# The first V blocks of an encoder layer, made by quarters of the contraction with partial sums in SBUF

### What is the reference?

```python
q = (x @ Wq.T + bq).reshape(b, s, h, dh) * cos(rot)
k = (x @ Wk.T + bk).reshape(b, s, h, dh) * sin(rot)
v = (x @ Wv.T + bv).reshape(b, s, h, dh)
scores = einsum('bshd,bthd->bhst', q, k) / sqrt(dh) * spiral_weight[None, :, None, None]
out = einsum('bhst,bthd->bshd', softmax(scores), v).reshape(b, s, d)
x = layernorm(x + out @ Wo.T + bo)
x = layernorm(x + gelu(x @ proj1.T + proj1_bias) @ proj2.T + proj2_bias)
```

### Which lines change?

V of chunks 0 and 1 of Wv for the core's own eight blocks (16 blocks) is computed first, in four passes over one quarter of the contraction each. A pass leaves 16 partial results in the eight PSUM banks in turn, and VectorE adds each to a float32 sum in SBUF (all of X, 16 sums), the bias with the first. The last pass writes V. The loads are put in the order of these passes, both bias rows are loaded at the start, and chunk 1 of Wv gets its own place. K and Q of head 0 and blocks 8 to 11 of chunk 0 follow. Of the V jobs in the heads eight fall away: heads 1, 2 and 4 to 7 carry nine jobs and head 3 eight, where each had ten. The PSUM banks of the jobs come from a table, and head 3's norm step moves from 12 to 13.

```diff
+V_SEQ = ([(0, b) for b in range(8)] + [(1, b) for b in range(8)]
+         + [(0, b) for b in range(8, 16)] + [(1, b) for b in range(8, 16)]
+         + [(c, b) for c in (2, 3) for b in range(16)])
+V_POS = {cb: n for n, cb in enumerate(V_SEQ)}
+V_JOBS = [4, 3, 3, 2, 3, 3, 3, 3, 4, 4, 4, 4, 4, 0, 0, 0]
 def jobs(h):
-    return 10 if h < 13 else 7 if h == 13 else 5 if h == 14 else 0
+    return 6 + V_JOBS[h] if h < 13 else 7 if h == 13 else 5 if h == 14 else 0
...
-    return "v", None, 12 + 4 * h + j - 6
+    return ("v",) + V_SEQ[20 + sum(V_JOBS[:h]) + j - 6]
...
+        wv1 = [H[:, 55296 + i * 2048:57344 + i * 2048] for i in range(4)]
+        part = [X[:, i * 1024:(i + 1) * 1024].bitcast(F32) for i in range(16)]
...
-            e.wait_ge(s_x[1], 16)
             load_bv(0)
-            e.wait_ge(d_v, 12)
             load_bv(1)
+            e.wait_ge(d_v, 18)
...
-            load(wk[0], wkt[0], s_wk[0])
             for g in range(4):
                 load(H[:, half(g, 2048)], xtc[g], s_x[g])
                 load(wslab[2 + g], wvc[g], s_wv[g])
+                load(H[:, half(4 + g, 2048)], xtc[4 + g], s_x[4 + g])
+                load(wv1[g], wvc[4 + g], s_wv1[g])
+            load(wk[0], wkt[0], s_wk[0])
             load(wslab[1], wqt[0], s_wq)
...
-                if h % 4 == 1 and h < 12:
-                    e.wait_ge(pe_v, 4 * h + 12)
+                if h == 1:
+                    e.wait_ge(pe_v, 24)
                     for g in range(4):
-                        load(wslab[2 + g], wvc[h + 3 + g], s_wv[g])
+                        load(wslab[2 + g], wvc[8 + g], s_wv[g])
+                if h == 9:
+                    e.wait_ge(pe_v, 48)
+                    for g in range(4):
+                        load(wslab[2 + g], wvc[12 + g], s_wv[g])
...
-                t.wait_ge(s_x[g], 16)
-                if g == 0:
-                    t.wait_ge(s_wk[0], 16)
-                for i in range(4 * g, 4 * g + 4):
-                    ins = k_mm(0, 0, i, 0)
-                if g == 3:
-                    ins.then_inc(pe_k, 1)
-                t.wait_ge(s_wv[g], 16)
-                for b in range(4):
+                for a in range(16):
+                    c, blk = V_SEQ[a]
+                    if a == 0:
+                        t.wait_ge(s_x[g], 16)
+                        t.wait_ge(s_wv[g], 16)
+                    if a == 4:
+                        t.wait_ge(s_x[4 + g], 16)
+                    if a == 8:
+                        t.wait_ge(s_wv1[g], 16)
+                    if g == 3 and a >= 8:
+                        t.wait_ge(d_v, a - 7)
+                    elif g > 0 or a >= 8:
+                        t.wait_ge(d_part, 16 * g + a - 7)
                     for i in range(4 * g, 4 * g + 4):
-                        ins = v_mm(b, i, 2 + b)
-                    if g == 3:
-                        ins.then_inc(pe_v, 1)
-            t.wait_ge(s_wq, 16)
-            for i in range(16):
-                ins = q_mm(0, i, 1)
-            ins.then_inc(pe_q, 1)
-            for g in range(4):
-                t.wait_ge(s_x[4 + g], 16)
-                for i in range(4 * g, 4 * g + 4):
-                    ins = k_mm(0, 1, i, 6)
-                if g == 3:
-                    ins.then_inc(pe_k, 1)
-                for i in range(4 * g, 4 * g + 4):
-                    ins = q_mm(1, i, 7)
-                if g == 3:
-                    ins.then_inc(pe_q, 1)
-                for b, to in ((4, 0), (5, 2), (6, 3), (7, 1)):
-                    if g == 0:
-                        if to == 0:
-                            t.wait_ge(a_k, 1)
-                        elif to == 1:
-                            t.wait_ge(a_q, 1)
-                        else:
-                            t.wait_ge(d_v, to - 1)
-                    for i in range(4 * g, 4 * g + 4):
-                        ins = v_mm(b, i, to)
-                    if g == 3:
-                        ins.then_inc(pe_v, 1)
+                        ins = v_mm(c, blk, i, a % 8, 4 * g, 4 * g + 4)
+                    ins.then_inc(pe_v if g == 3 else pe_part, 1)
...
+            t.wait_ge(s_wk[0], 16)
             t.wait_ge(d_v, 9)
-            v_job(10, 5)
+            k_job(0, 0)
             t.wait_ge(d_v, 10)
-            k_job(3, 4)
+            k_job(1, 1)
+            t.wait_ge(s_wq, 16)
             t.wait_ge(d_v, 11)
+            q_job(0, 2)
+            t.wait_ge(d_v, 12)
+            q_job(1, 3)
+            t.wait_ge(d_v, 15)
+            k_job(2, 6)
+            t.wait_ge(d_v, 13)
+            v_job(8, 4)
+            t.wait_ge(d_v, 14)
+            v_job(9, 5)
+            t.wait_ge(d_v, 17)
+            v_job(10, 4)
+            t.wait_ge(d_v, 16)
+            k_job(3, 7)
+            t.wait_ge(d_v, 18)
             v_job(11, 5, 0, 11)
...
+            a.wait_ge(d_v, 16)
             k_out(0, 0)
+            k_out(0, 1)
+            k_square(0, 0)
             q_out(0, 0)
-            k_out(0, 1)
             q_out(0, 1)
-            k_square(0, 0)
             q_square(0, 0, 2)
...
-            for m in range(12):
-                v_out(m, ((2, 3, 4, 5), (0, 2, 3, 1), (5, 4, 5, 5))[m // 4][m % 4])
-                if m == 10:
+            for g in range(4):
+                v.drain()
+                for a in range(16):
+                    c, blk = V_SEQ[a]
+                    if g < 3:
+                        v.wait_ge(pe_part, 16 * g + a + 1)
+                    else:
+                        v.wait_ge(pe_v, a + 1)
+                    if g == 0 and a % 8 == 0:
+                        v.wait_ge(s_bv[c], 16)
+                    if g < 3:
+                        v.tensor_add(part[a], bank[a % 8],
+                                     bv_bc[c] if g == 0 else part[a]).then_inc(d_part, 1)
+                    else:
+                        v.tensor_add(v_blk(c, blk), bank[a % 8], part[a]).then_inc(d_v, 1)
+            for blk in range(8, 12):
+                v_out(0, blk, 4 + blk % 2)
+                if blk == 10:
```

More of the change, by code:

```diff
@@ L51, in job @@
         return "q", h + 1, j - 4
-    return "v", None, 12 + 4 * h + j - 6
+    return ("v",) + V_SEQ[20 + sum(V_JOBS[:h]) + j - 6]
 def job_ends(h, j):
     if h < 13:
-        return (16 * j + 15) // 10
+        return (16 * j + 15) // jobs(h)
     return (16 * j + 15) // 8 if j < 6 else 15
 def begun(h, tc):
-    n = 10 * tc if h < 13 else 8 * tc if h == 14 or tc < 12 else 48 + 4 * tc
+    n = jobs(h) * tc if h < 13 else 8 * tc if h == 14 or tc < 12 else 48 + 4 * tc
     return min(n, 16 * jobs(h))
+JOBS = [(h, j) for h in range(16) for j in range(jobs(h))]
+JOB_BANK = {job(h, j): 6 + n % 2 for n, (h, j) in enumerate(JOBS)}
 def norm_step(h):
-    return 13 if h == 13 else 12
+    return 13 if h in (3, 13) else 12
 def turn(h, tc):
@@ L203, in build @@
         s_wv = [sem(f"s_wv{i}") for i in range(4)]
+        s_wv1 = [sem(f"s_wv1{i}") for i in range(4)]
         s_w = [sem(f"s_w{i}") for i in range(NRING)]
@@ L215, in build @@
         pe_k, pe_q, pe_v = sem("pe_k"), sem("pe_q"), sem("pe_v")
+        pe_part, d_part = sem("pe_part"), sem("d_part")
         pe_nsum, pe_nall = sem("pe_nsum"), sem("pe_nall")
@@ L272, in _ @@
             for i in range(33):
-                if i == 8:
-                    e.wait_ge(d_v, 16)
+                if i == 5:
+                    e.wait_ge(d_v, 24)
                     load_bv(2)
@@ L358, in _ @@
                 load(wslab[2 + g], wvc[g], s_wv[g])
+                load(H[:, half(4 + g, 2048)], xtc[4 + g], s_x[4 + g])
+                load(wv1[g], wvc[4 + g], s_wv1[g])
+            load(wk[0], wkt[0], s_wk[0])
             load(wslab[1], wqt[0], s_wq)
-            for i in range(4, 16):
+            for i in range(8, 16):
                 load(H[:, half(i, 2048)], xtc[i], s_x[i])
@@ L439, in q_mm, with v_mm @@
                                 start=(i == 0), stop=(i == 15))
-            def v_mm(blk, i, b):
+            def v_mm(c, blk, i, b, i0=0, i1=16):
+                w = wv1[i // 4] if c == 1 else wslab[2 + i // 4]
                 return t.matmul(bank[b], x_t(blk // 4, i)[:, half(blk % 4, 128)],
-                                wslab[2 + i // 4][:, half(i % 4, 512)],
-                                start=(i == 0), stop=(i == 15))
+                                w[:, half(i % 4, 512)],
+                                start=(i == i0), stop=(i == i1 - 1))
             def norm_sums(h, dst):
@@ L511, in k_job, with q_job @@
                 ins.then_inc(pe_k, 1)
+            def q_job(c, b):
+                for i in range(16):
+                    ins = q_mm(c, i, b)
+                ins.then_inc(pe_q, 1)
             def v_job(blk, b, i0=0, i1=16):
                 for i in range(i0, i1):
-                    ins = v_mm(blk, i, b)
+                    ins = v_mm(0, blk, i, b)
                 if i1 == 16:
                     ins.then_inc(pe_v, 1)
[L519 to L524, removed]
+            t.wait_ge(s_wk[0], 16)
             t.wait_ge(d_v, 9)
```

(58 more changed lines are left out.)

### What does the profiler show before the change?

One profiled execution on the slowest core, in us unless ns is written; L12 is line 12 of the kernel. 1 busy time (PEld: TensorE's weight loads), 2 busy tenths in 40 slices (PEclk: granted clock), 3 DMA queues, 4 the chain that ended last, 5 costly groups with the idle time before them and its releaser, 6 DMA issues.

```text
span 1833.2 us, 22216 instructions; the slowest of 8 cores (1830.0 to 1833.2 us)
## 1 busy us (share of the span) xinstructions
PE 1792.2 (98%) x8281; PEld 815.0 (44%) x8448; DVE 679.0 (37%) x793; ACT 535.2 (29%) x538; POOL 144.6 (8%) x252
## 2 busy tenths in 40 slices
PE   6999999999999999999999999999999999999998
PEld 2444444444444444444444444444444444444444
DVE  1156666766666766779630000000000030110315
ACT  1155555555555555673221111111110000000001
POOL 2000000100010000110000000000000000000011
PEclk9999999999999999999999999999999999999999
DMA  9835221422243214365876444444443374454675
GB/s 152 139 67 104 58 58 43 94 55 54 57 92 67 50 35 70 58 101 148 246 153 123 71 79 79 71 81 75 75 80 70 69 169 84 92 100 85 142 146 173
DMA packets 70888, 172.44 MB, mean 94 GB/s; under 512 B 22912, under 2 KB 22912, under 8 KB 68480
## 3 DMA queue, kind: packets, MB, share of 16 engines
q0 software_dynamic: 29952, 109.07, 36.2%
q1 hardware_dynamic: 39680, 59.85, 10.7%
q10 hardware_dynamic: 1152, 2.10, 0.3%
HBM read 248.58 MB, written 27.26 MB: 150 GB/s over the span
## 4 chain that ended last, share of the span: by engine, by line
PE 96%; DMA 1%; issue 1%; ACT 1%; DVE 1%; DVEq 0%; POOL 0%; ACTq 0%; POOLq 0%
PE ps L768 24%; PE ps L739 22%; PE ps L442 12%; PE ps L434 12%; PE ps L438 6%; PE ps L589 6%; PE ps L642 6%; PE ps L709 4%; PE ps L728 2%; DMA W<-wvc 1%; PE ps L609 1%; PE ps L599 1%; ACT X L856 1%; PE ps L784 0%; DVE X L1010 0%
## 5 line engine op out<-in xcount | busy, mean ns | idle before, releaser
L739 PE MATMUL ps<-X,W 128*128 128x512 bf16 x1881 | 412.5, 379 | 2.1
L768 PE MATMUL ps<-W,H 128*128 128x512 bf16 x1866 | 410.1, 379 | 2.0
L856 ACT ACTIVATE X<-ps,neg_b 128x1024 bf16<-128x1024 f32 x256 | 284.3, 1112 | 267.4 <-PE ps L642 260.2
L1010 DVE TENSOR_TENSOR X<-X 128x1024 f32<-128x1024 f32 x224 | 274.4, 1225 | 196.7 <-ACT X L856 185.6
L739 PEld LDWEIGHTS ps<-X,W 128*128 128x128 bf16 x1920 | 187.8, 98 | 226.6
L768 PEld LDWEIGHTS ps<-W,H 128*128 128x128 bf16 x1904 | 186.3, 98 | 224.6
L1089 DVE TENSOR_TENSOR X<-ps,bo_bc 128x512 f32<-128x512 f32 x24 | 16.6, 691 | 675.6 <-PE ps L768 673.9
L442 PE MATMUL ps<-W,H 128*128 128x512 bf16 x1007 | 252.9, 384 | 6.5 <-DMA W<-wvc 4.9
L899 ACT ACTIVATE H<-ps,b_sb 128x1024 bf16<-128x1024 f32 x64 | 71.2, 1113 | 353.2 <-PE ps L739 347.6
L442 PEld LDWEIGHTS ps<-W,H 128*128 128x128 bf16 x1024 | 100.0, 100 | 128.1 <-issue 16.8
L589 PE MATMUL ps<-X,H 128*128 128x512 bf16 x499 | 149.4, 379 | 2.9 <-ACT X L856 1.7
(11 more groups left out here) (113 smaller groups left out, 960.4 us busy)
## 6 DMA issues: line engine op xcount, KB each, us to landing
W<-p1t POOLq DMA_DIRECT2D x62, 512.0 KB, 5.1
W<-p2n POOLq DMA_DIRECT2D x60, 512.0 KB, 7.8
H<-xtc POOLq DMA_DIRECT2D x16, 512.0 KB, 46.5
W<-wvc POOLq DMA_DIRECT2D x16, 512.0 KB, 13.0
W<-wqt POOLq DMA_DIRECT2D x16, 512.0 KB, 6.5
xpieces<-xn SPq DMA_DIRECT2D x32, 256.0 KB, 3.0
xbo_scr<-xpieces SPq DMA_DIRECT2D x32, 256.0 KB, 3.8
H<-xbo_scr SPq DMA_DIRECT2D x8, 1024.0 KB, 7.3
```

The costliest lines, as they stand in the source:

```text
L739: ins = t.matmul(bank[b0 + c], wslab[ring(ho)][:, half(i, 128)], X[:, i * 1024 + c * 512:i * 1024 + (c + 1) * 512], start=(i == 0), stop=( ...
L768: ins = t.matmul(bank[s], hid[k][:, half(s, 128)], w[:, half(i, 512)], start=(k == 0), stop=(k == (31 if p == 3 and s == 7 else 63)))
L856: a.activation(out=pbuf[n % 3], in_=pair[turn(h, tc) % 2], func=AF.Exp, bias=neg_b[:, h:h + 1]).then_inc(a_exp, 1)
L1010: v.tensor_add(acc, acc, pbuf[n % 3]).then_inc(d_acc, 1)
```

### How long did it take before?

| | before |
|---|---|
| time, median of three runs | 1835.18 us |
| the profiled execution: its own time | 1834.92 us |
| the profiled execution: span of its slowest core | 1833.2 us |
| spans of the eight cores | 1830.0 to 1833.2 us |
| TensorE (PE) busy | 1792.2 us, 98% |
| VectorE (DVE) busy | 679.0 us, 37% |
| ScalarE (ACT) busy | 535.2 us, 29% |
| chain that ended last | PE 96%, DMA 1%, issue 1%, ACT 1%, DVE 1% |
| first matmul / first score matmul of head 0 | 13.04 us / 86.23 us |

### Did it help?

Run time stayed within half a per cent, down by 0.27%.

| | before | after |
|---|---|---|
| time, median | 1835.16 us (10 runs, with the three of above) | 1830.11 us (10 runs) |
| ratio after to before | | 0.9973, 95% interval 0.9963 to 0.9984 |
| the profiled execution: its own time | 1834.92 us | 1830.17 us |
| the profiled execution: span of its slowest core | 1833.2 us (core 0) | 1828.3 us (core 5) |
| spans of the eight cores | 1830.0 to 1833.2 us | 1825.9 to 1828.3 us |

The kernel is 5.05 us faster (1835.16 - 1830.11).

A forecast was written before the change was run, and what follows sets the result against it. TensorE bounds the kernel nearly throughout. First matmul at about 14.5 us, plus 89.7, 2.7 and about 0.5, makes 107.4 us against 113.8; the gain of about 6.4 gives 1829.0 us, range 1825.5 to 1833.0.

The forecast's parts named there:

- The cause: Opening, before head 0's first score: too few matmuls per load (6.6 us of loads feed 4.3 us), an 11 us loss.
- VectorE off the path: Opening passes: each partial sum takes about 0.69 us against 0.86 us for four matmuls, with eight banks between them.
- The first matmul: Start of the kernel: the two bias rows may put TensorE's first matmul at about 14.5 us, against 13.04 before.
- The slow first matmuls: Start of the opening: 2.7 us extra for slow first matmuls; the first twenty before took 7.0 us for 4.3.
- The 89.7 us that I wrote for 416 matmuls: Opening: TensorE's time for the 416 matmuls before head 0's first score, the largest term of the 107.4 us.
- Lasting to the end: From head 0's first score to the kernel's end: the gain of about 6.4 us should last.
- The way to end slower: Opening passes: loads of 4.0 us, 2.2 us waits, half-clock restarts; takes back 14 to 19 us, near 1845; slower 0.06.

### Why was the prediction right?

I had forecast 1829.0 us, from 6.4 us saved in the opening; it took 1830.11.

**The cause.** I had read the loss in the opening as too few matmuls per load: two loads in 6.6 us for 20 matmuls of 4.3 us. That holds, and it is the main cause of the gain: after the change a quarter has four loads and 64 matmuls, and TensorE, which before waited 4.9 us for pieces of Wv on the slowest core and then ran for a while at a granted clock of 0.50 (1.2 GHz), does not wait once on any core between its first matmul and the first score of head 0. Compared like with like on the slowest cores (the kernel before, plus the 27.6 us of the 128 matmuls that it did later), the first score came at 113.8 us before and at 107.7 after, 6.1 us earlier. With the same order of work but eight blocks per quarter, kept in PSUM, TensorE waited 4.3 us again on the slowest core, fell below the full clock again, and the kernel took 1835.1 to 1836.8 us (one run of seven 1859.5), the whole gain gone. So it is the 16 blocks in flight, which the partial sums in SBUF make possible, that bring it. With only the bias row moved out of the way of the old opening, it took 1834.4 to 1835.3 us, no gain; there the late row made TensorE wait 0.9 us in the mean at another place, so that the row may have a share of some 0.8 us (an estimate) in the old opening's loss. With it moved, six cores held a granted clock of 1.00 from 25 to 40 us, where one did before, in one profiled execution each.

**VectorE off the path.** I had said that 0.69 us per partial sum fits into the 0.86 us of four matmuls. It does: VectorE took 0.69 us and then waited 0.17 us for TensorE, from its fourth sum on nearly throughout, and no wait of TensorE for VectorE is seen there. The Trainium skill, "VectorE: DVE Perf Modes", gives in "The TRN2 errata" (N + 151) / 0.96 ns for a float32 add of two tensors, 691 ns for N = 512; this trace agrees, also with one operand in PSUM.

**The first matmul.** I had put it at about 14.5 us; it came at 15.3. This term was mis-sized. The two bias rows, issued at the start, cost 2.5 to 3.8 us per core: with them moved behind the first piece of Wv the first matmul came at 11.4 to 12.8 us. I had allowed 1.5 us for them (14.5 less the 13.04 of before). The Trainium skill, "DMA: Bandwidth & Descriptors", says in "Queues, rings and completion order" that each DMA engine takes turns between the queues that have work; that the rows, on SyncE's queue, held back x and Wv on GpSimd's fits it. What share of the engines' time they took was not measured.

**The slow first matmuls.** I had allowed 2.7 us, from the first twenty of before; they cost 2.06 us (8.97 us for 32, against 6.91). This error and that of the first matmul nearly cancel, by luck, so that the first score came at 107.7 us where I had said 107.4. (The 89.7 us that I wrote for 416 matmuls are 0.2156 us each, not the 0.215 named beside them, which gives 89.4; 0.216 was measured.)

**Lasting to the end.** I had said that the gain at the first score would last. In TensorE it did: its last row of matmuls starts 6.5 us earlier, slowest core against slowest core, so heads with nine jobs instead of ten cost nothing. But the time fell by 5.05 us, not 6.4. I had read the loss off the slowest core of one execution, where it was among the largest; each core against itself, the first score came 3.1 to 6.2 us earlier, 4.4 in the mean, and the spans fell 4.2 in the mean. The size of 6.4 held for such a core alone. Before, the first scores lay 3.05 us apart (83.18 to 86.23) and the core with the latest one was the slowest; after, they lie 1.07 us apart, and the slowest core is one with a long end: the layer norm and the stores behind the last matmul took 11.5 us there, and 9.9 on the slowest core before. This part varies from core to core in both kernels (9.7 to 11.9 us before, 9.8 to 11.6 after, span less the start of TensorE's last row); why was not tried, and I had no term for it.

**The way to end slower.** I had feared loads of 4.0 us each, so that every pass would wait and restart at half clock. The loads moved 170 GB/s through the passes, kept ahead, and no pass waited; at the 3.0 us per load that the kernel without the partial sums shows, four loads take some 12 us (an estimate) and the pass computes for 13.8. The fear was not idle: with 32 matmuls to three loads two quarters did wait about 2 us each on the slowest core, and the one after the second such wait ran 1.7 us too long.

### What carries over to other kernels?

In an opening that is bound by loads, count matmuls per load and not only loads: keeping more results in flight per piece of the contraction, with partial sums in SBUF when PSUM is full, can turn waiting into work at the price of one VectorE add per group, as long as the add (0.69 us here) is shorter than the group (0.86 us). Put loads that are needed late, such as bias rows, behind the pieces that the first matmul needs, but ahead of the moment at which a full set of PSUM banks waits for them (here such a wait took back 0.6 to 2.05 us). Judge such a change on all cores, each against itself: the metric takes the slowest one, and which one that is can change (the mean core gained 4.2 us here, the slowest 4.9).

### What did the runs show of the hardware that I had not expected?

The first matmuls are slow while the granted clock already reads 1.00. After the change the first groups of four come 1.63 and 1.25 us apart on VectorE's side, against 0.86 later, and the stretch from 15 to 20 us is listed with a granted clock of 1.00. That column does not show this loss; the spacing of matmuls does. What makes them slow, no run here shows.

A wait of about 2 us did not always cost clock. With the bias rows behind the first piece of Wv, core 6 waited 2.00 us and its next 32 matmuls took 8.75 us at a granted clock of 0.81 (24 to 33 us), while core 4 waited 2.05 us and its next 32 took 7.07 us.

Nearly full clock on all eight cores at once: in the five profiled executions the mean granted clock of every core was 0.997 to 0.999, with TensorE 98% busy on the slowest.
